# A gated graph network on one core: the first step takes its input products first, and small reorderings at both ends

## Chip, core and metric

The kernel runs on one core of one Trainium2 chip. Its time is the device time in microseconds; the median over several executions is given. A profile is one execution recorded by the hardware profiler, with its own time.

## What is computed

128 graphs of 128 nodes with 128 features. The input is normalised and cut at zero, three layers of a gated recurrent cell follow, and the input is added at the end:

```
h = max(layernorm(x), 0)
A = (adj != 0)
for i in range(3):
    m    = h @ weight[i]
    aggr = A^T @ m                      # per graph
    gi, gh = aggr @ w_ih.T + b_ih, h @ w_hh.T + b_hh
    r = sigmoid(i_r + h_r);  z = sigmoid(i_z + h_z)
    n = tanh(i_n + r * h_n)
    h = (1 - z) * n + z * h
out = x + h
```

## The kernel before

Four graphs side by side make a tile of 128 x 512 numbers (a "quad"). Four tiles are a batch, and there are 8 batches. A step is one layer of one tile, so a batch has 12 steps: tiles 0 to 3 of layer 0, then of layer 1, then of layer 2. The whole run has 96 steps; batches 1 to 5 go through a loop in steady order, the head (batch 0 and a part of the next) and the tail are written out.

Values are kept as a high and a low half in f16. A product is therefore three matmuls: high by high, high by low, low by high (`product`, L332 to L337). The weight of a layer is multiplied into `w_ih` once at the start (`fold`), for three layers into three PSUM tiles; the folded weights, split in two, are `wgi`. In one step TensorE does six products: the state's and the input's share of r, of z and of n (`whh` by `hT`, `wgi` by `aggT`), which is 18 matmuls of 512 columns, and the aggregation (`aggregate`, L351) of the following step, 8 small ones.

Around TensorE every step is a relay. ScalarE copies the aggregate's high half out of PSUM (`agg_hi`, L504), VectorE subtracts it for the low half (`agg_lo`, L674). Sigmoid r (L508) leads to the reset `n = (n + b) * r` on VectorE (L723), after which the input's n product is added onto it; sigmoid z (L513) and tanh (L518) lead to the new state (VectorE L710, L718, GpSimd L892 for z * h). The state is split in two (ScalarE L524, GpSimd L873) and SyncE's DMA transposes it (L269) into `nat`, from which the next layer's aggregation reads. That transpose lies four steps ahead of its use.

In the head the order of each engine is written out by hand. ScalarE: `head_relu`, `head_first_tile` (four pieces, L488), `whh_hi`, `wgi_hi(0)`, the four norm pieces of tile 1 (L456), `agg_hi(0, 0)`, `head_first_hi(1)` (L500), the two copies of folded weights, and then norms of tile 2 around the first sigmoid r. VectorE: statistics (L754), moments (L646), the low halves of tile 0 (L768), the split of `whh` (L778), the cast of the adjacency (`head_cast`, L661), and so on; GpSimd: the inverse deviations (L833, L835), shifts (L839, L843), `first_h32` (L847), the cast of tile 3 (L867). SyncE issues loads and transposes in one queue; each waits in its place.

Every engine works strictly in its own written order, and semaphores order the engines against one another. The low half of tile 2 (`head_first_lo(2)`) and then `agg_lo(0, 1)` stand in this order in VectorE's list; ScalarE has `head_first_hi(2)` and then `agg_hi(0, 1)`. In the last step of all, z, n and the state are done in two halves of 256 columns, to shorten the chain behind the last matmul; sigmoid r is done whole.

Of the kernel before, what the change touches and what calls it, by code (L numbers as in the profile page):

```python
# [5 lines left out]
P = 128  # L6
QUAD = 4
# [40 lines left out]

XT_LOAD_AT = (1, 2, 3, 4)


# [33 lines left out]
def gnn_program(nc, x, x_t, adj, packed, out):  # L85
# [10 lines left out]
    with ExitStack() as ctx:  # L96
# [6 lines left out]
        def sem(name):  # L103
# [74 lines left out]
            sem("warm_made"), sem("relu_made"), sem("head_zero"), sem("head_normed"),  # L178
            sem("head_hi"), sem("head_lo"))
        head_mean, mean_negated, next_split, head_hidden, fold_copied = sem("head_mean"), sem("mean_negated"), sem("next_split"), sem("head_hidden"), sem("fold_copied")  # L180

# [12 lines left out]
        def folded(l):  # L194
            return (fold_ps, z_ps, normed_ps[:, 0, :])[l][:, 0:GATES * P]

# [47 lines left out]
        def _(sp):  # L244
# [36 lines left out]
            def slot(kind, b, t):  # L281
                if new := due(X_LOAD_AT, kind, b, t):
                    load_x(*new)
                if new := due(ADJ_LOAD_AT, kind, b, t):
                    sp.wait_ge(adj_ready[new[1]], new[0])
                    load_adj(*new)
                if live(kind, t - 1) and last_layer(t - 1):
                    store(kind, b, t - 1)
                if new := due(FIRST_LO_AT, kind, b, t):
                    turn_first(*new)  # L290
                if live(kind, t - 1) and not last_layer(t - 1):
                    turn(b, t - 1)
                if new := due(XT_LOAD_AT, kind, b, t, ahead=0):
                    load_xt(*new)
# [36 lines left out]
        def _(pe):  # L331
# [33 lines left out]
            def hidden_n(kind, b, t):  # L365
                l, j = layer_tile(t)
                wait(pe, h_ready, steps_to(b, t - 2))
                if kind == HEAD and t == 1:

                    pe.wait_ge(adj_ready[1], 1)  # L370
                if final(kind, t):
                    for part in range(2):
                        product(half_n(part), whh, hT[:, l, j, :, half(part)], 2)
                else:
                    product(n_ps[:, t % 2, :], whh, hT[:, l, j], 2)

            def slot(kind, b, t, late=False, first=False):

                if live(kind, t):
                    l, j = layer_tile(t)  # L380
                    agg = aggT[:, t % 2]
                    pe.wait_ge(agg_lo_ready, steps_to(b, t))
                    product(r_ps[:, :], wgi[:, l], agg, 0, first=False).then_inc(r_made, 1)
                    if first:
                        product(n_ps[:, t % 2, :], whh, hT[:, l, j], 2).then_inc(head_hidden, 1)
                        pe.wait_ge(fold_copied, 1)
                    wait(pe, z_ready, steps_to(b, t - 1))
                    if final(kind, t):
                        for part in range(2):
                            product(half_z(part), whh, hT[:, l, j, :, half(part)], 1, last=False)  # L390
                            product(half_z(part), wgi[:, l], agg[:, :, half(part)], 1, first=False).then_inc(z_made, 1)
                    else:
                        product(z_ps[:, :], whh, hT[:, l, j], 1, last=False)
                if live(kind, t + 1):
                    aggregate(kind, b, t + 1)
                if live(kind, t) and not final(kind, t):
# [35 lines left out]
            fold(2)  # L432
            pe.wait_ge(wlo_ready, 1)
            hidden_r(0, 0)
            pe.wait_ge(wlo_ready, 2)
# [17 lines left out]
        def _(act):  # L453
# [29 lines left out]
            def head_first_tile():  # L483
                act.wait_ge(relu_made, QUAD)
                act.wait_ge(rstd_ready, 1)
                for q in range(QUAD):
                    cols = slice(q * P, (q + 1) * P)
# [18 lines left out]
            def r_sigmoid(b, t):  # L506
                act.wait_ge(r_made, steps_to(b, t))
                nc.scalar.activation(r_buf[:, t % 2, :], r_ps[:, :], ACT.Sigmoid,  # L508
                                     bias=bias_rz[:, 0:1], scale=1 / WSCALE).then_inc(r_ready, 1)

            def z_sigmoid(b, t):
# [25 lines left out]
            def slot(kind, b, t):  # L537
                if live(kind, t):
                    r_sigmoid(b, t)
# [46 lines left out]
            wgi_hi(0)  # L586
            for q in range(QUAD):
                head_norm(1, q)
            agg_hi(0, 0)
            head_first_hi(1)  # L590
            copy_folded(1)
            copy_folded(2)
            act.wait_ge(fold_copied, 2)
            head_norm(2, 0)
            head_norm(2, 1)
            act.wait_ge(bias_ready, 2)
            r_sigmoid(0, 0)
            head_norm(2, 2)
            head_norm(2, 3)
            head_first_hi(2)  # L600
            agg_hi(0, 1)
            z_sigmoid(0, 0)
# [30 lines left out]
        def _(dve):  # L633
# [43 lines left out]
            def last_reset(b, t, part):  # L677
                dve.wait_ge(r_ready, steps_to(b, t))
                nc.vector.scalar_tensor_tensor(half_n(part), half_n(part), bias_hn[:, :], r_buf[:, t % 2, half(part)],
# [67 lines left out]

            def head_stats(j):
                if j >= 2:
                    dve.wait_ge(x_loaded[j], 16)  # L750
                for q in range(QUAD):
# [3 lines left out]
                done.then_inc(stats_made, 1)  # L755

# [4 lines left out]
            def head_minus_mean():  # L761
                dve.wait_ge(moments_ready, 1)
                nc.vector.tensor_scalar(shift[:, 0, :], mean_var[:, 0, :, 0], -1.0, None, ALU.mult).then_inc(head_mean, 1)

            def head_first_tile_lo(q):
                cols = slice(q * P, (q + 1) * P)
                dve.wait_ge(head_hi, q + 1)
                nc.vector.scalar_tensor_tensor(nat[:, 0, 0, 1, cols], x_nat[:, 0, cols], rstd[:, 0, q:q + 1],  # L768
                                               nat[:, 0, 0, 0, cols], ALU.mult, ALU.subtract).then_inc(head_lo, 1)

            def head_first_lo(j):
                dve.wait_ge(head_hi, parts_to(j))
                nc.vector.tensor_tensor(nat[:, 0, j, 1, :], normed_ps[:, j % 2, :], nat[:, 0, j, 0, :],
# [16 lines left out]
            head_moments(1)  # L790
            for q in range(QUAD):
                head_first_tile_lo(q)
            split_lo(0, whh, w_raw[:, WHH_AT:WHH_AT + GATES * P])
            head_cast(0)
            nc.vector.tensor_tensor(bias_rz[:, :], w_raw[:, BIAS_AT:BIAS_AT + 2],
                                    w_raw[:, BIAS_AT + GATES:BIAS_AT + GATES + 2], ALU.add).then_inc(bias_ready, 1)
            nc.vector.tensor_scalar(bias_hn[:, :], w_raw[:, BIAS_AT + GATES + 2:BIAS_AT + GATES + 3], WSCALE, None,
                                    ALU.mult).then_inc(bias_ready, 1)
            head_stats(2)
            head_moments(2)  # L800
            split_wgi()
            agg_lo(0, 0)
            head_first_lo(1)
            head_cast(1)
            head_stats(3)
            head_moments(3)
            dve.wait_ge(bias_ready, 2)
            dve.wait_ge(head_hidden, 1)
            reset(0, 0)
            dve.wait_ge(wlo_ready, 2)  # L810
            nc.vector.memset(fold_ps[:, :], 0.0).then_inc(zero_made, 1)
# [18 lines left out]
        def _(pool):  # L830
# [96 lines left out]
            inverse_std(0, 0)  # L927
            for j in (1, 2):
                inverse_std(0, j)
                shifted(0, j)  # L930
            first_h32(0, 0)
            inverse_std(0, TILES - 1)
            shifted(0, TILES - 1)
            first_h32(0, 1)
            times_state(HEAD, 0, 0)
            head_cast(3)
            first_h32(0, 2)
            times_state(HEAD, 0, 1)
            state_lo(0, 0)
            times_state(HEAD, 0, 2)  # L940
            state_lo(0, 1)
# [41 lines left out]
```

## Time and profile before

| what | value |
|---|---|
| time, median of 3 runs | 434.18 us (433.92 to 434.4) |
| the profiled execution | 433.97 us |
| its span, first to last instruction | 432.2 us |
| TensorE (PE) busy | 424.9 us, 98% |
| VectorE (DVE), ScalarE (ACT), GpSimd (POOL) busy | 329.8, 343.1, 344.0 us |
| granted TensorE clock | 1.00 throughout |

An engine's busy time is the time in which an instruction of it runs; a share of the span is an average over parts that have different limits. The profiled execution's own time lies 1.8 us above its span and 0.21 us below the median.

### The profile page before, as it was taken

How to read it: one execution, taken by the hardware profiler on the slowest of the kernel's cores; microseconds unless marked ns; L12 is line 12 of the kernel's file. 1: busy time of each engine (PE TensorE's matmuls, PEld its weight loads, DVE VectorE, ACT ScalarE, POOL GpSimd, SP SyncE). 2: the span in 40 equal slices, each digit the busy share in tenths (PEclk: the TensorE clock that was granted, in tenths of full speed). 3: DMA queues.
4: the chain of work that ended last, by engine and by line, in shares of the span. 5: the costliest groups of instructions: out<-in, count | busy, mean ns of one | idle time of the engine just before them, and what ended most of it. 6: DMA issues, size and time to landing. Idle time of an engine off the chain costs nothing.

```text
span 432.2 us, 8308 instructions
## 1 busy us (share of the span) xinstructions
PE 424.9 (98%) x2530; PEld 215.6 (50%) x2530; DVE 329.8 (76%) x706; ACT 343.1 (79%) x621; POOL 344.0 (80%) x373
## 2 busy tenths in 40 slices
PE   8999999999999999999999999999999999999996
PEld 3445555555454545454545454545454545454543
DVE  7868898778777778787878777878787778676665
ACT  6978987888788877888878887888877888776764
POOL 3988798778987799868998689886899778976465
PEclk9999999999999999999999999999999999999999
DMA  7598553885458843586436863368542874334432
GB/s 209 141 192 219 107 139 89 194 208 97 121 81 226 171 111 95 132 211 152 111 103 148 215 138 101 97 166 218 107 116 77 192 210 80 99 95 104 94 76 73
DMA packets 120981, 59.59 MB, mean 138 GB/s; under 512 B 103552, under 2 KB 104832, under 8 KB 120960
## 3 DMA queue, kind: packets, MB, share of 16 engines
q1 hardware_dynamic: 120096, 58.48, 56.4%
q10 hardware_dynamic: 864, 0.86, 0.6%
q8 instruction: 10, 0.16, 0.2%
q14 instruction: 11, 0.09, 0.1%
HBM read 25.76 MB, written 8.39 MB: 79 GB/s over the span
## 4 chain that ended last, share of the span: by engine, by line
PE 92%; DVE 2%; POOL 2%; DMA 2%; issue 1%; ACT 1%; SPq 0%; DVEq 0%; POOLq 0%
PE agg_ps L351 10%; PE r_ps L337 9%; PE r_ps L336 9%; PE r_ps L335 9%; PE n_ps L336 9%; PE n_ps L335 9%; PE n_ps L337 9%; PE z_ps L336 9%; PE z_ps L335 9%; PE z_ps L337 9%; DMA nat<-hT 1%; POOL h L847 1%; DMA x_nat<-in_x 1%; DVE stats L754 0%; ACT x_nat L480 0%
## 5 line engine op out<-in xcount | busy, mean ns | idle before, releaser
L892 POOL TENSOR_TENSOR p_buf<-z_buf,h 128x512 f32<-128x512 f32 x96 | 121.2, 1262 | 5.5 <-ACT z_buf L513 4.2
L710 DVE SCALAR_TENSOR_TENSOR n_ps<-z_buf,n_ps 128x512 f32<-128x512 f32 x95 | 66.1, 696 | 74.8 <-ACT n_ps L518 74.4
L873 POOL TENSOR_TENSOR hT<-h,hT 128x512 f16<-128x512 f32 x64 | 74.1, 1157 | 59.5 <-ACT hT L524 58.7
L518 ACT ACTIVATE n_ps<-n_ps,w_raw 128x512 f32<-128x512 f32 x95 | 62.9, 662 | 44.1 <-PE n_ps L337 44.1
L508 ACT ACTIVATE r_buf<-r_ps,bias_rz 128x512 f32<-128x512 f32 x96 | 66.0, 687 | 24.6 <-PE r_ps L337 21.5
L674 DVE TENSOR_TENSOR aggT<-agg_ps,aggT 128x512 f16<-128x512 f32 x96 | 65.9, 686 | 16.3 <-ACT aggT L504 16.1
L723 DVE SCALAR_TENSOR_TENSOR n_ps<-n_ps,bias_hn,r_buf 128x512 f32<-128x512 f32 x95 | 71.6, 754 | 0.8 <-ACT r_buf L508 0.5
L718 DVE TENSOR_TENSOR h<-p_buf,n_ps 128x512 f32<-128x512 f32 x94 | 64.5, 686 | 4.2 <-POOL p_buf L892 1.0
L513 ACT ACTIVATE z_buf<-z_ps,bias_rz 128x512 f32<-128x512 f32 x95 | 65.0, 684 | 1.6
L351 PEld LDWEIGHTS agg_ps<-adj,nat 128*128 128x128 f16 x768 | 50.8, 98 | 24.2 <-DMA nat<-hT 1.2
L504 ACT ACTIVATE aggT<-agg_ps 128x512 f16<-128x512 f32 x96 | 56.3, 587 | 7.5 <-PE agg_ps L351 6.8
L351 PE MATMUL agg_ps<-adj,nat 128*128 128x128 f16 x768 | 58.6, 219 | 1.0 <-DMA nat<-hT 0.7
L456 ACT ACTIVATE normed_ps<-x_nat,shift,rstd 128x128 f32<-128x128 f32 x124 | 55.8, 455 | 0.6 <-POOL shift L843 0.6
L881 POOL TENSOR_TENSOR x_out<-h,x_out 128x512 f32<-128x512 f32 x30 | 38.1, 1269 | 6.3 <-DVE h L718 6.3
L524 ACT ACTIVATE hT<-h 128x512 f16<-128x512 f32 x64 | 39.8, 622 | 3.5 <-DVE h L718 3.4
L847 POOL TENSOR_TENSOR h<-hT 128x512 f32<-128x512 f16 x32 | 37.1, 1158 | 0.0
L335 PE MATMUL n_ps<-aggT,wgi 128*128 128x512 f16 x96 | 36.3, 378 | 0.2 <-DVE n_ps L723 0.2
L335 PE MATMUL r_ps<-hT,whh 128*128 128x512 f16 x96 | 36.4, 379 | 0.1
L335 PE MATMUL r_ps<-aggT,wgi 128*128 128x512 f16 x96 | 36.4, 379 | 0.0
L336 PE MATMUL r_ps<-aggT,wgi 128*128 128x512 f16 x96 | 36.4, 379 | 0.0
L337 PE MATMUL r_ps<-aggT,wgi 128*128 128x512 f16 x96 | 36.4, 379 | 0.0
L337 PE MATMUL r_ps<-hT,whh 128*128 128x512 f16 x96 | 36.4, 379 | 0.0
(118 smaller groups left out, 813.8 us busy)
## 6 DMA issues: line engine op xcount, KB each, us to landing
adj_raw<-in_adj SPq DMA_DIRECT2D x32, 256.0 KB, 3.0
x_out<-in_x_t SPq DMA_DIRECT2D x32, 256.0 KB, 2.9
out<-x_out SPq DMA_DIRECT2D x31, 256.0 KB, 2.2
x_nat<-in_x SPq DMA_DIRECT2D x29, 256.0 KB, 2.9
nat<-hT SPq DMA_TRANSPOSE x64, 3.1
hT<-nat SPq DMA_TRANSPOSE x32, 3.1
w_raw<-in_packed SPq DMA_DIRECT2D x1, 256.0 KB, 4.7
x_nat<-in_x ACTq DMA_DIRECT2D x1, 256.0 KB, 5.5
```

The costliest lines, as they stand in the source:

```text
L335: nc.tensor.matmul(ps, w[:, 0, cols], h[:, 0, :], start=first, stop=False, skip_group_check=onto)
L336: nc.tensor.matmul(ps, w[:, 0, cols], h[:, 1, :], start=False, stop=False, skip_group_check=onto)
L337: return nc.tensor.matmul(ps, w[:, 1, cols], h[:, 0, :], start=False, stop=last, skip_group_check=onto)
L351: last = nc.tensor.matmul(agg_ps[:, q * P:(q + 1) * P], nat[:, l, j, part, q * P:(q + 1) * P], adj16[:, j, q, :], start=(part == 0), stop= ...
L508: nc.scalar.activation(r_buf[:, t % 2, :], r_ps[:, :], ACT.Sigmoid, bias=bias_rz[:, 0:1], scale=1 / WSCALE).then_inc(r_ready, 1)
L513: nc.scalar.activation(z_buf[:, t % 2, :], z_ps[:, :], ACT.Sigmoid, bias=bias_rz[:, 1:2], scale=1 / WSCALE).then_inc(z_ready, 1)
L674: nc.vector.tensor_tensor(aggT[:, t % 2, 1, :], agg_ps[:, :], aggT[:, t % 2, 0, :], ALU.subtract).then_inc(agg_lo_ready, 1)
L710: nc.vector.scalar_tensor_tensor(n_ps[:, p, :], z_buf[:, p, :], 1.0, n_ps[:, p, :], ALU.subtract, ALU.mult).then_inc(q_ready, 1)
L718: nc.vector.tensor_tensor(target, p_buf[:, p, :], n_ps[:, p, :], ALU.subtract).then_inc(h_ready, 1)
L723: nc.vector.scalar_tensor_tensor(n_ps[:, t % 2, :], n_ps[:, t % 2, :], bias_hn[:, :], r_buf[:, t % 2, :], ALU.add, ALU.mult).then_inc(rgh_ ...
L873: nc.gpsimd.tensor_tensor(hT[:, l + 1, j, 1, :], h32[:, l + 1, j, :], hT[:, l + 1, j, 0, :], ALU.subtract).then_inc(lo_ready, 1)
L892: made = nc.gpsimd.tensor_tensor(p_buf[:, p, cols], z_buf[:, p, cols], h32[:, l, j, cols], ALU.mult)
```

## The change

In the first step of the program TensorE takes the input's share of r and z first, and then the state's share of r, n and z. The second folded weight moves to another PSUM tile, since z's is now written earlier. ScalarE, VectorE, GpSimd and SyncE get other orders in the head: VectorE makes the high half of tile 0's fourth graph, in place of ScalarE; the cast of tile 0's adjacency moves ahead of the split of `whh`; the cast of tile 1 moves from VectorE to GpSimd; tile 2's statistics are divided around the split of `wgi` and the aggregate's low half; its norm pieces go behind sigmoid r; `agg_hi(0, 1)` goes ahead of `head_first_hi(2)`. In batch 0 the loads of the transposed input are issued in slots 4 to 7 in place of 1 to 4. The last step's sigmoid r is done in two halves.

```diff
+FIRST_XT_LOAD_AT = (4, 5, 6, 7)
...
         def folded(l):
-            return (fold_ps, z_ps, normed_ps[:, 0, :])[l][:, 0:GATES * P]
+            return (fold_ps, n_ps[:, 0, :], normed_ps[:, 0, :])[l][:, 0:GATES * P]
...
-                if new := due(XT_LOAD_AT, kind, b, t, ahead=0):
+                if kind == HEAD and t < STEPS:
+                    if t in FIRST_XT_LOAD_AT:
+                        load_xt(0, FIRST_XT_LOAD_AT.index(t))
+                elif new := due(XT_LOAD_AT, kind, b, t, ahead=0):
                     load_xt(*new)
...
                 if kind == HEAD and t == 1:
 
-                    pe.wait_ge(adj_ready[1], 1)
+                    pe.wait_ge(adj_ready[0], 1)
...
                     pe.wait_ge(agg_lo_ready, steps_to(b, t))
-                    product(r_ps[:, :], wgi[:, l], agg, 0, first=False).then_inc(r_made, 1)
                     if first:
+
+                        product(r_ps[:, :], wgi[:, l], agg, 0, last=False)
+                        product(z_ps[:, :], wgi[:, l], agg, 1, last=False)
+                        pe.wait_ge(first_T_ready[j], 16)
+                        product(r_ps[:, :], whh, hT[:, l, j], 0, first=False).then_inc(r_made, 1)
+                        pe.wait_ge(fold_copied, 1)
                         product(n_ps[:, t % 2, :], whh, hT[:, l, j], 2).then_inc(head_hidden, 1)
-                        pe.wait_ge(fold_copied, 1)
-                    wait(pe, z_ready, steps_to(b, t - 1))
-                    if final(kind, t):
+                        product(z_ps[:, :], whh, hT[:, l, j], 1, first=False).then_inc(z_made, 1)
+                    else:
+                        product(r_ps[:, :], wgi[:, l], agg, 0, first=False).then_inc(r_made, 1)
+                        wait(pe, z_ready, steps_to(b, t - 1))
...
             fold(1)
             fold(2)
-            pe.wait_ge(wlo_ready, 1)
-            hidden_r(0, 0)
             pe.wait_ge(wlo_ready, 2)
             slot(HEAD, 0, 0, late=True, first=True)
...
+            def last_r(b, t):
+                act.wait_ge(r_made, steps_to(b, t))
+                for part in range(2):
+                    nc.scalar.activation(r_buf[:, t % 2, half(part)], r_ps[:, half(part)], ACT.Sigmoid,
+                                         bias=bias_rz[:, 0:1], scale=1 / WSCALE).then_inc(r_ready, 1)
...
             head_first_tile()
             whh_hi()
             wgi_hi(0)
-            for q in range(QUAD):
-                head_norm(1, q)
+            head_norm(1, 0)
+            head_norm(1, 1)
             agg_hi(0, 0)
+            head_norm(1, 2)
+            head_norm(1, 3)
             head_first_hi(1)
             copy_folded(1)
             copy_folded(2)
             act.wait_ge(fold_copied, 2)
-            head_norm(2, 0)
-            head_norm(2, 1)
             act.wait_ge(bias_ready, 2)
             r_sigmoid(0, 0)
-            head_norm(2, 2)
-            head_norm(2, 3)
+            for q in range(QUAD):
+                head_norm(2, q)
+            agg_hi(0, 1)
             head_first_hi(2)
-            agg_hi(0, 1)
             z_sigmoid(0, 0)
...
+            def head_last_graph_hi():
+
+                dve.wait_ge(warm_made, 1)
+                dve.wait_ge(relu_made, QUAD)
+                dve.wait_ge(rstd_ready, 1)
+                cols = slice((QUAD - 1) * P, TILE)
+                nc.vector.scalar_tensor_tensor(nat[:, 0, 0, 0, cols], x_nat[:, 0, cols], rstd[:, 0, QUAD - 1:QUAD],
+                                               aggT[:, 1, 1, 0:P], ALU.mult, ALU.max).then_inc(head_last_hi, 1)
...
             head_moments(1)
-            for q in range(QUAD):
+            head_last_graph_hi()
+            for q in (QUAD - 1, *range(QUAD - 1)):
                 head_first_tile_lo(q)
+            head_cast(0)
             split_lo(0, whh, w_raw[:, WHH_AT:WHH_AT + GATES * P])
-            head_cast(0)
...
-            head_stats(2)
-            head_moments(2)
+            head_stats(2, 0)
             split_wgi()
             agg_lo(0, 0)
+            head_stats(2, 1)
+            head_moments(2)
             head_first_lo(1)
-            head_cast(1)
             head_stats(3)
-            head_moments(3)
             dve.wait_ge(bias_ready, 2)
             dve.wait_ge(head_hidden, 1)
             reset(0, 0)
+            head_moments(3)
             dve.wait_ge(wlo_ready, 2)
             nc.vector.memset(fold_ps[:, :], 0.0).then_inc(zero_made, 1)
             head_first_lo(2)
...
             inverse_std(0, 0)
-            for j in (1, 2):
-                inverse_std(0, j)
-                shifted(0, j)
+            inverse_std(0, 1)
+            shifted(0, 1)
+            head_cast(1)
+            inverse_std(0, 2)
+            shifted(0, 2)
             first_h32(0, 0)
             inverse_std(0, TILES - 1)
             shifted(0, TILES - 1)
+            times_state(HEAD, 0, 0)
             first_h32(0, 1)
-            times_state(HEAD, 0, 0)
             head_cast(3)
-            first_h32(0, 2)
             times_state(HEAD, 0, 1)
             state_lo(0, 0)
+            first_h32(0, 2)
```

## Rows read from the trace of the kernel before

**Rows 1.** Stretch of the middle: us, busy by engine (instructions), clock, DMA share, GB/s

```profile
88.00:140.00 52.00, 52.00 (x313) 26.51 (x312) 40.39 (x87) 42.29 (x76) 43.55 (x46) 1.00 0.64 143
```

**Rows 2.** Timeline, 6 to 12.5 us: start, us, engine, line, op, out<-in, count

```profile
6.18 1.01 POOL L835 TENSOR_TENSOR rstd<-var_eps,minus_half 128x4 f32<-128x4 f32 x1
6.43 1.23 DVE L768 SCALAR_TENSOR_TENSOR nat<-x_nat,rstd,nat 128x128 f16<-128x128 f32 x4 [0.61 <-ACT nat L488]
...
7.68 1.34 SPq L262 DMA_TRANSPOSE hT<-nat  x1
...
8.20 0.68 DVE L661 TENSOR_TENSOR adj<-adj_raw,n_ps 128x512 f16<-128x512 int32 x1
...
9.82 0.38 DVE L646 BATCH_NORM_AGGREGATE mean_var<-stats 128x2 f32<-128x6 f32 x4
...
10.56 0.68 DVE L674 TENSOR_TENSOR aggT<-agg_ps,aggT 128x512 f16<-128x512 f32 x1
...
10.97 0.38 PE L335 MATMUL r_ps<-hT,whh 128*128 128x512 f16 x1
...
11.88 0.20 POOL L843 TENSOR_TENSOR shift<-shift,rstd 128x4 f32<-128x4 f32 x1
...
12.04 0.38 PE L337 MATMUL r_ps<-aggT,wgi 128*128 128x512 f16 x1
```

**Rows 3.** DMA issues of tile 0's and tile 1's adjacency: KB each, us to landing

```profile
adj_raw<-in_adj SPq DMA_DIRECT2D x1, 256.0 KB, 5.2
...
adj_raw<-in_adj SPq DMA_DIRECT2D x1, 256.0 KB, 5.6
```

**Rows 4.** Timeline, 12.9 to 16.6 us

```profile
12.96 0.67 ACT L508 ACTIVATE r_buf<-r_ps,bias_rz 128x512 f32<-128x512 f32 x1
...
13.53 0.83 ACT L456 ACTIVATE normed_ps<-x_nat,shift,rstd 128x128 f32<-128x128 f32 x2
...
14.39 0.60 ACT L500 ACTIVATE nat<-normed_ps 128x512 f16<-128x512 f32 x1
...
14.89 0.59 ACT L504 ACTIVATE aggT<-agg_ps 128x512 f16<-128x512 f32 x1
...
15.63 0.68 DVE L674 TENSOR_TENSOR aggT<-agg_ps,aggT 128x512 f16<-128x512 f32 x1
...
16.59 0.38 PE L335 MATMUL r_ps<-aggT,wgi 128*128 128x512 f16 x1
```

**Rows 5.** Timeline, 17.8 to 28 us; idle before and releaser in brackets

```profile
17.82 1.94 POOL L867 TENSOR_SCALAR adj<-adj_raw 128x512 f16<-128x512 int32 x1
...
19.38 0.39 PE L335 MATMUL n_ps<-aggT,wgi 128*128 128x512 f16 x1 [0.23 <-DVE n_ps L723]
...
20.85 1.26 POOL L892 TENSOR_TENSOR p_buf<-z_buf,h 128x512 f32<-128x512 f32 x1
...
23.34 1.23 SPq L269 DMA_TRANSPOSE nat<-hT  x1
...
27.81 0.62 PE L351 MATMUL agg_ps<-adj,nat 128*128 128x128 f16 x8 [0.69 <-DMA nat<-hT]
```

**Rows 6.** DMA view: transposes of the page, of 23.34 with its packet, of 146.51

```profile
nat<-hT SPq DMA_TRANSPOSE x64, 3.1
...
nat<-hT SPq DMA_TRANSPOSE x1, 4.4
...
q8 instruction: 1, 0.02, 60.1%
...
hT<-nat SPq DMA_TRANSPOSE x1, 5.0
```

**Rows 7.** Timeline of the last step, 426.5 to 427.5 us

```profile
426.55 0.47 ACT L530 ACTIVATE z_buf<-z_ps,bias_rz 128x256 f32<-128x256 f32 x1
...
427.10 0.73 POOL L892 TENSOR_TENSOR p_buf<-z_buf,h 128x256 f32<-128x256 f32 x1 [0.35 <-ACT z_buf L530]
427.17 0.28 PE L335 MATMUL n_ps<-aggT,wgi 128*128 128x256 f16 x1
```

More of the change, by code:

```diff
@@ L179, in gnn_program @@
             sem("head_hi"), sem("head_lo"))
+        head_last_hi = sem("head_last_hi")
         head_mean, mean_negated, next_split, head_hidden, fold_copied = sem("head_mean"), sem("mean_negated"), sem("next_split"), sem("head_hidden"), sem("fold_copied")
@@ L382, in slot @@
                     pe.wait_ge(agg_lo_ready, steps_to(b, t))
-                    product(r_ps[:, :], wgi[:, l], agg, 0, first=False).then_inc(r_made, 1)
                     if first:
-                        product(n_ps[:, t % 2, :], whh, hT[:, l, j], 2).then_inc(head_hidden, 1)
-                        pe.wait_ge(fold_copied, 1)
-                    wait(pe, z_ready, steps_to(b, t - 1))
-                    if final(kind, t):
+                        product(r_ps[:, :], wgi[:, l], agg, 0, last=False)
[3 more added lines that the diff above has]
+                        pe.wait_ge(fold_copied, 1)
+                        product(n_ps[:, t % 2, :], whh, hT[:, l, j], 2).then_inc(head_hidden, 1)
+                        product(z_ps[:, :], whh, hT[:, l, j], 1, first=False).then_inc(z_made, 1)
+                    else:
+                        product(r_ps[:, :], wgi[:, l], agg, 0, first=False).then_inc(r_made, 1)
+                        wait(pe, z_ready, steps_to(b, t - 1))
+                    if first:
+                        pass
+                    elif final(kind, t):
                         for part in range(2):
@@ L395, in slot @@
                     aggregate(kind, b, t + 1)
-                if live(kind, t) and not final(kind, t):
+                if live(kind, t) and not final(kind, t) and not first:
                     product(z_ps[:, :], wgi[:, l], agg, 1, first=False).then_inc(z_made, 1)
@@ L485, in head_first_tile @@
                 act.wait_ge(rstd_ready, 1)
-                for q in range(QUAD):
+                for q in range(QUAD - 1):
                     cols = slice(q * P, (q + 1) * P)
@@ L537, in slot @@
             def slot(kind, b, t):
-                if live(kind, t):
+                if final(kind, t):
+                    last_r(b, t)
+                elif live(kind, t):
                     r_sigmoid(b, t)
@@ L677, in last_reset @@
             def last_reset(b, t, part):
-                dve.wait_ge(r_ready, steps_to(b, t))
+                dve.wait_ge(r_ready, steps_to(b, t) + part)
                 nc.vector.scalar_tensor_tensor(half_n(part), half_n(part), bias_hn[:, :], r_buf[:, t % 2, half(part)],
@@ L746, in slot, with head_stats @@
                     cast_adj(*new)
-            def head_stats(j):
+            def head_stats(j, part=None):
                 if j >= 2:
                     dve.wait_ge(x_loaded[j], 16)
-                for q in range(QUAD):
+                for q in range(QUAD) if part is None else (2 * part, 2 * part + 1):
                     if j == 0 or (j == 1 and q % 2 == 0):
@@ L754, in head_stats @@
                     done = nc.vector.bn_stats(stats[:, j % 2, q, :], x_nat[:, j, q * P:(q + 1) * P])
-                done.then_inc(stats_made, 1)
+                if part != 0:
+                    done.then_inc(stats_made, 1)
             def head_moments(j):
@@ L763, in head_minus_mean @@
                 nc.vector.tensor_scalar(shift[:, 0, :], mean_var[:, 0, :, 0], -1.0, None, ALU.mult).then_inc(head_mean, 1)
+            def head_last_graph_hi():
[5 more added lines that the diff above has]
+                                               aggT[:, 1, 1, 0:P], ALU.mult, ALU.max).then_inc(head_last_hi, 1)
             def head_first_tile_lo(q):
                 cols = slice(q * P, (q + 1) * P)
-                dve.wait_ge(head_hi, q + 1)
+                if q + 1 < QUAD:
+                    dve.wait_ge(head_hi, q + 1)
+                else:
+                    dve.wait_ge(head_last_hi, 1)
                 nc.vector.scalar_tensor_tensor(nat[:, 0, 0, 1, cols], x_nat[:, 0, cols], rstd[:, 0, q:q + 1],
@@ L771, in head_first_lo @@
             def head_first_lo(j):
-                dve.wait_ge(head_hi, parts_to(j))
+                dve.wait_ge(head_hi, parts_to(j) - 1)
                 nc.vector.tensor_tensor(nat[:, 0, j, 1, :], normed_ps[:, j % 2, :], nat[:, 0, j, 0, :],
@@ L790, in _ @@
             head_moments(1)
-            for q in range(QUAD):
+            head_last_graph_hi()
+            for q in (QUAD - 1, *range(QUAD - 1)):
                 head_first_tile_lo(q)
+            head_cast(0)
             split_lo(0, whh, w_raw[:, WHH_AT:WHH_AT + GATES * P])
-            head_cast(0)
             nc.vector.tensor_tensor(bias_rz[:, :], w_raw[:, BIAS_AT:BIAS_AT + 2],
```

## The prediction

> **What bounds the kernel now.** I first read the table of stretches. In the middle of the run TensorE is busy for all of its 52 us, at the full granted clock of 1.00 (the 2.4 GHz level) [rows 1]. There TensorE works through a fixed list of products without a hole, so nothing in that part can give or cost time, and every hole in TensorE's row outside it counts in full. I looked for the holes in the timeline, at both ends, where the diff works as well. Times without a name are us from the span's start.
>
> At the start the reader sees one hand-ordered relay. ScalarE makes the high half of tile 0 in four pieces, VectorE the low half until 7.66, SyncE issues the transpose at 7.68, VectorE casts the adjacency at 8.20, and VectorE's low half of the aggregate ends at 10.56 + 0.68 = 11.24 [rows 2]. TensorE's first state product starts at 10.97, and products follow each other by (12.04 - 10.97)/5 = 0.214 us [rows 2]. From there to 27 TensorE has two holes: about 0.40 at 19.38 (TensorE's last z product of step 1 leaves room from 18.98 on and the n product waits for the reset; the row itself says 0.23 behind a modelled end), and one before the aggregation of step 4 at 27.81, which waits for the transpose that SyncE issued at 23.34 [rows 5]. The row gives 0.69 idle behind a modelled end; counted by the 0.215 spacing TensorE could have gone on at 26.97, so it is 0.84. After that there is none until the last step.
>
> The list of DMA issues then shows that this transpose took 4.4 us to land where the median of 64 is 3.1, with one 16 KB instruction packet (queue q8) at 25.2, in the middle of its data [rows 6]. Of the transposes of the run, three had such a packet in their data phase; they took 4.4 to 5.0 us, the first and the last of them stand in [rows 6]. I call this the collision. The packets come about every 20 us, at a fixed place in an instruction stream; only TensorE issues enough instructions for that, which is my reading and no row's.
>
> **The change, step by step.**
>
> *Tile 0 (saves little).* The fourth graph's high half moves from ScalarE to VectorE. VectorE waits for rstd and relu until about 5.95 and then does one more piece of about 0.31 (1.23 for four) [rows 2], but does not wait for ScalarE's fourth. The low halves end at about 7.33 in place of 7.66. The transpose goes out 0.3 earlier and lands at 10.5. The cast now comes ahead of the split of whh, but tile 0's adjacency lands only at 2.60 + 5.2 = 7.80 [rows 3], so it runs 7.84 to 8.52 (before 8.20 to 8.88). Aggregation 8.57 to 9.19, ScalarE's copy 9.23 to 9.81. On VectorE stand behind the cast: split 0.48, two bias operations 0.14, two statistics 0.43, split of wgi 0.44, so the low half of the aggregate runs 9.92 to 10.60.
>
> There is a rule that speaks against this. The Trainium skill (SBUF, State Buffer; Who interferes with whom) says that a VectorE operation with two SBUF inputs and a GpSimd operation that reads SBUF hold one port pair in turn, the loser waiting for the whole of the other. The new operation has two SBUF inputs and would start beside GpSimd's pow. In the trace four such operations began at 6.43 while the pow ran 6.18 to 7.19 [rows 2], so I take no wait here.
>
> *First step on TensorE (starts 0.3 earlier, delivers r later).* All 18 products stay. The first is now the input's r, released at 10.60, so TensorE starts at about 10.66, 0.3 ahead of 10.97. But r needs nine products in place of six (the input's z comes between): r is complete at 10.66 + 8 x 0.215 + 0.38 = 12.76, against 12.42. Sigmoid r 12.80 to 13.47, reset to 14.27; TensorE reaches the n product at 14.39, no hole. The state's products for step 1 wait for the second transpose: its low half on VectorE moves behind half of the statistics and the moments, 11.30 to 11.98, so it lands at about 12.0 + 3.1 = 15.1 and TensorE goes on at 15.2 (before 15.30). So far the change is 0.1 ahead.
>
> *ScalarE's orders (the term that decides).* Before, two of tile 2's four norm pieces ran ahead of sigmoid r, which started at 12.96, and the other two at 13.53, then the high half at 14.39, the aggregate's copy at 14.89, and VectorE's low half of it at 15.63 [rows 4]. Now all four stand behind sigmoid r. They begin at 12.80 + 0.57 = 13.37 (tile 2's moments end at 11.38 and GpSimd needs 1.9 from there, as 9.82 + 0.38 to 12.08 in [rows 2]: the same 13.3). GpSimd's cast of tile 1 is covered: its data land at 3.54 + 5.6 = 9.14 [rows 3], the cast takes 1.94 [rows 5] and ends at 11.1. Four pieces by 0.385 give 14.91 for the aggregate's copy, as before. But the high half of tile 2 now comes behind that copy: 14.91 + 0.49 = 15.40, ending at 15.99. VectorE's order has not changed: it does tile 2's low half first and the low half of the aggregate after it. So the copy that ScalarE moved forward waits in VectorE's queue: 16.03, then 16.63 to 17.31. TensorE takes the input's r of step 1 at 17.36 where it took it at 16.59 [rows 4]: 0.77 late, standing idle from 16.49. Behind it are sigmoid z (15.9 for 15.37) and tanh.
>
> *Through steps 1 to 3.* Sigmoid r 18.21, the new state 18.55, reset 19.16 to 19.91, n product 19.97 against 19.38: the hole there shrinks from 0.40 to 0.23, 0.59 stays. TensorE then runs through and reaches the aggregation of step 4 at 26.97 + 0.58 = 27.55. Its transpose: sigmoid z of step 1 ends at 21.32, so GpSimd's product starts at 21.4 for 20.85 [rows 5], the low half of the state ends 0.56 later, and SyncE issues at 23.9. The loads of x_t that stood behind this transpose (24.61 and on) move to slots 4 to 7; two loads of x remain behind it. Landing is bounded from both sides: 3.1 us gives 27.0, earlier than TensorE itself, thus 27.55 (gain 0.26); 4.4 us gives 28.3, thus 28.37 (loss 0.56). TensorE and transpose have moved by nearly the same, 0.58 and 0.56, so a packet tied to TensorE's stream comes at 25.8, inside data that run from about 25.05 to 26.5. I take 4.4 and +0.56. Moving the loads is priced at nothing: they were issued 1.2 us behind the transpose on the same queue, and most of the 64 transposes have a load behind them and still make the median of 3.1 [rows 6]; if the three loads were after all what made it 4.4, this is the case of the missed collision below. The later transposes have the same shift as TensorE.
>
> *Last r in halves (costs 0.1).* TensorE's hole of 0.16 before the n product at 427.17 shrinks by 0.15 since the first reset starts 0.2 earlier. But ScalarE now spends about 2 x 0.35 for 0.57, so sigmoid z slips from 426.55 to 426.60 or, with the full durations of 0.47 and 0.45, to 426.7 or a little more. GpSimd had been waiting for just that sigmoid and works back to back until 429.38, and the last result waits for it [rows 7]. The gain on tanh disappears in VectorE's row of four half operations. Bounds +0.05 and +0.15; I take +0.1.
>
> **The sum.** 0.56 + 0.1 = +0.66 against the profiled execution, 433.97 (span 432.2): 434.63. The median of the runs is 0.21 above it, so 434.84, said as 434.8. A change under 0.2% (0.87 us) is not told from none here, so this is "same".
>
> **The rivals.**
> *The collision is missed.* If the packet comes outside the data, the transpose takes 3.1 and TensorE sets the time: -0.26 + 0.1 = -0.16, 434.0. For it: 61 of 64 transposes; against: both move alike, and the margin to either side is 0.7.
> *The first step pays as meant (faster, the other side).* If VectorE got the aggregate of step 1 by 15.8, TensorE would keep its 0.1 lead, the hole of 0.40 would close, and without the collision so would that of 0.84: -1.2, 433.0. Decided by whether the low half of the aggregate ends before 16.5. Against it is the order in VectorE's code, behind four norms and two copies, 17.3.
> *Port wait (slower).* VectorE's new piece held until GpSimd's pow ends at 7.2 makes the low halves end at 8.4, the cast 0.56 later, and all from sigmoid r on 0.5 later: +1.15, 435.3. That is what the rule named above would do; the rows speak against it.
> *The hand-off slips further (slower).* If the two copies or POOL's chain slip by 0.3 more (a wider gap than I counted at five hand-overs), the transpose lands at 28.6 and beyond: +1.0, 435.2. It decides from a landing at 28.6.
>
> **How the numbers follow.** Forecast 50%, its own range 434.5 to 435.05. Collision missed 24%. Faster as meant 7%. Port wait 5%, further slip 14%. Half of the missed collisions lie above 433.9. Range 433.7 to 435.3, which leaves out the fast rival, a little of the missed collision and the worst of the slips. Faster 0.08, same 0.73, slower 0.19.
>
> **What would show it.** First product near 10.7; sigmoid r near 12.8, norm pieces behind it; VectorE's low half of the aggregate of step 1 starting near 16.6 behind the low half of tile 2, TensorE idle 0.7 to 0.9 before 17.4; the transpose of step 0's state issued near 23.9; the aggregation of step 4 at 28.4 with the collision, 27.5 without; no hole until the last step; the last result 0.1 later. Wrong if VectorE's low half is ready before 16.5, or if a hole appears in the middle.

## The result: 0.26% slower, inside the range but not the likeliest case

The changed kernel took 435.14 us (median of 11 runs, 433.72 to 435.55) against 433.92 us before (11 runs, 433.07 to 434.4). The ratio is 1.0026 with a 95% interval of 1.0016 to 1.0035, about +1.1 us. I had said +0.66, with "no change that can be told" at 0.73. By the line of 0.2% that I drew there this is slower, which had 0.19.

The page of the changed kernel, part 1 (busy time, share, instructions): TensorE does the same 2530 matmuls, within 0.4 us of the same busy time. The profiled execution took 435.49 us, 1.52 more than the one before.

```profile
PE 425.3 (98%) x2530; PEld 215.5 (50%) x2530; DVE 329.3 (76%) x706; ACT 342.8 (79%) x621; POOL 345.8 (80%) x374
```

The timeline of the changed kernel, 8 to 30 us, lets one lay the head beside [rows 2, 4, 5]. The columns are as there, and "..." marks lines left out here and in all that follows.

```profile
8.36 0.69 DVE L682 TENSOR_TENSOR adj<-adj_raw,n_ps 128x512 f16<-128x512 int32 x1
...
11.24 0.38 PE L340 MATMUL r_ps<-aggT,wgi 128*128 128x512 f16 x1 [0.17 <-DVE aggT L695]
...
13.47 0.69 ACT L521 ACTIVATE r_buf<-r_ps,bias_rz 128x512 f32<-128x512 f32 x1 [0.98 <-PE r_ps L342]
...
14.05 1.60 ACT L468 ACTIVATE normed_ps<-x_nat,shift,rstd 128x128 f32<-128x128 f32 x4
...
15.59 0.58 ACT L517 ACTIVATE aggT<-agg_ps 128x512 f16<-128x512 f32 x1
...
16.07 0.58 ACT L513 ACTIVATE nat<-normed_ps 128x512 f16<-128x512 f32 x1
...
16.68 0.69 DVE L808 TENSOR_TENSOR nat<-normed_ps,nat 128x512 f16<-128x512 f32 x1 [0.76 <-ACT nat L513]
...
17.29 0.68 DVE L695 TENSOR_TENSOR aggT<-agg_ps,aggT 128x512 f16<-128x512 f32 x1
...
18.02 0.39 PE L340 MATMUL r_ps<-aggT,wgi 128*128 128x512 f16 x1 [0.80 <-DVE aggT L695]
...
22.08 1.27 POOL L928 TENSOR_TENSOR p_buf<-z_buf,h 128x512 f32<-128x512 f32 x1 [0.49 <-ACT z_buf L532]
...
24.57 1.23 SPq L271 DMA_TRANSPOSE nat<-hT  x1
...
29.27 0.62 PE L356 MATMUL agg_ps<-adj,nat 128*128 128x128 f16 x8 [0.90 <-DMA nat<-hT]
```

Three things are to be seen. ScalarE's copy of step 1's aggregate ends at 16.17, and VectorE is idle at that moment, but its next entry is tile 2's low half, which waits (0.76) for the ScalarE operation behind the copy. TensorE starts step 1's r product 1.43 later than before. And the first product comes at 11.24, later than before and not earlier.

The transpose issued at 24.57 is that of step 0's state, on which the aggregation of step 4 waits. Its DMA issue (us to landing), and the instruction packet at 26.5 (packets, MB, share of a window of 0.1 us):

```profile
nat<-hT SPq DMA_TRANSPOSE x1, 4.7
...
q8 instruction: 1, 0.02, 77.1%
```

The distance from TensorE's first product to step 1's r product is 6.78 (before: 16.59 - 10.97 = 5.62), and from there to the aggregation of step 4 it is 11.25 (before 11.22). The first distance hardly depends on when the first loads land, which differs by a microsecond and more from one execution to the next (five profiles with the changed orders have 6.78 or 6.79), so I use such distances below. From the aggregation of step 4 to the last step's r product all 14 profiles have 397.22 to 397.24 us. So what a profiled execution gains or loses against another lies ahead of that aggregation, but for less than 0.1 us in the last step. The 1.52 us are 0.27 for the first product, 1.16 to step 1's r product, 0.03 to the aggregation and 0.06 at the end.

### The profile page after: what moved, and what is told of

Its sections match the earlier page's. It is cut to its first block, busy times and chain, and to the rows that moved or that the text cites. A ratio compares the mean times of both kernels' runs of the same rounds, so it can differ in the third digit from the quotient of the medians.

```text
span 433.7 us, 8308 instructions
## 1 busy us (share of the span) xinstructions
PE 425.3 (98%) x2530; PEld 215.5 (50%) x2530; DVE 329.3 (76%) x706; ACT 342.8 (79%) x621; POOL 345.8 (80%) x374
## 4 chain that ended last, share of the span: by engine, by line
PE 92%; DMA 2%; ACT 2%; DVE 1%; POOL 1%; issue 0%; SPq 0%; POOLq 0%; DVEq 0%; ACTq 0%
PE agg_ps L356 10%; PE r_ps L340 9%; PE r_ps L342 9%; PE r_ps L341 9%; PE z_ps L342 9%; PE z_ps L340 9%; PE z_ps L341 9%; PE n_ps L342 9%; PE n_ps L340 9%; PE n_ps L341 9%; DMA adj_raw<-in_adj 1%; DMA nat<-hT 1%; ACT normed_ps L468 1%; POOL p_buf L928 0%; ACT r_buf L521 0%
## 5 line engine op out<-in xcount | busy, mean ns | idle before, releaser
L340 PE MATMUL r_ps<-hT,whh 128*128 128x512 f16 x96 | 36.4, 379 | 0.0
L341 PE MATMUL r_ps<-hT,whh 128*128 128x512 f16 x96 | 36.4, 379 | 0.0
L342 PE MATMUL r_ps<-hT,whh 128*128 128x512 f16 x96 | 36.4, 379 | 0.0
```

The costliest lines, as they stand in the source:

```text
L340: nc.tensor.matmul(ps, w[:, 0, cols], h[:, 0, :], start=first, stop=False, skip_group_check=onto)
L341: nc.tensor.matmul(ps, w[:, 0, cols], h[:, 1, :], start=False, stop=False, skip_group_check=onto)
L342: return nc.tensor.matmul(ps, w[:, 1, cols], h[:, 0, :], start=False, stop=last, skip_group_check=onto)
```

## Experiments

Each kernel was timed in five rounds beside the kernel before, whose medians in the three series were 433.90 (e1 to e4), 433.77 (e5 to e8) and 433.86 (e9 to e12). The brackets give the ratio to it and its 95% interval. The changed kernel itself was not timed again. Three of its variants keep the two orders of step 1's aggregate as they are (e3, e4 and e9 below, 434.89 to 434.93, ratios 1.0019 to 1.0025), and serve to compare with.

**One list against the other (two runs, e1 and e5).**

```diff
 # e1: VectorE of the changed kernel      # e5: ScalarE of the changed kernel
-            head_first_lo(2)
             agg_lo(0, 1)
+            head_first_lo(2)
...
-            agg_hi(0, 1)
             head_first_hi(2)
+            agg_hi(0, 1)
```

> The changed kernel with two lines of VectorE's list swapped: the low half of step 1's aggregate ahead of the low half of tile 2. Theory (order mismatch is the largest term): TensorE's idle time before step 1's r product falls from 0.8 to about 0.1 us or less, the state transpose of step 0 goes out 0.4 to 0.9 us earlier, and the time is 0.4 to 0.9 us below the changed kernel, 434.3 to 434.7. Rival (the loss comes from the late first loads and the port, not from this order): no change against the changed kernel, 435.1.

> The changed kernel with ScalarE's old order of two operations: the high half of tile 2 first, then the copy of step 1's aggregate. VectorE's list stays. Theory (mismatch of the two lists): the high half ends 0.5 us sooner, VectorE stops waiting sooner, step 1's aggregate is ready 0.5 us sooner, TensorE's idle time there falls from 0.8 to 0.3, and up to 0.5 us of the time comes back, about 434.6. Rival (the mismatch costs nothing at the end, since the transpose of step 0's state sets the time): no change against the changed kernel, about 435.0.

Measured: 434.32 (1.0010, 0.9999 to 1.0021) and 434.22 (1.0009, 0.9998 to 1.0021). The timeline of the first, then of the second:

```profile
11.51 0.38 PE L340 MATMUL r_ps<-aggT,wgi 128*128 128x512 f16 x1 [0.18 <-DVE aggT L695]
...
15.86 0.58 ACT L517 ACTIVATE aggT<-agg_ps 128x512 f16<-128x512 f32 x1
...
16.47 0.69 DVE L695 TENSOR_TENSOR aggT<-agg_ps,aggT 128x512 f16<-128x512 f32 x1 [0.28 <-ACT aggT L517]
17.08 0.68 DVE L808 TENSOR_TENSOR nat<-normed_ps,nat 128x512 f16<-128x512 f32 x1
...
17.33 0.38 PE L340 MATMUL r_ps<-aggT,wgi 128*128 128x512 f16 x1
...
20.41 0.39 PE L340 MATMUL n_ps<-aggT,wgi 128*128 128x512 f16 x1 [0.53 <-DVE n_ps L744]
```

```profile
10.95 0.38 PE L340 MATMUL r_ps<-aggT,wgi 128*128 128x512 f16 x1 [0.17 <-DVE aggT L695]
...
17.37 0.39 PE L340 MATMUL r_ps<-aggT,wgi 128*128 128x512 f16 x1 [0.43 <-DVE aggT L695]
```

With its own list turned, VectorE takes the copy 0.03 us after it ends. The distance from first product to step 1's r product falls from 6.78 to 17.33 - 11.51 = 5.82 with VectorE's list turned, and to 6.42 with ScalarE's. So the mismatch of the two lists costs 0.96 of the 1.16 there. Not all of it reaches the end: with VectorE's list turned, the hole before step 1's n product (20.41) grew from 0.19 to 0.69, and to the aggregation of step 4 it is 17.24 from the first product, where the kernels with the mismatch have 17.72 to 18.03. In time, either cure took the kernel from 0.26% above the kernel before to about 0.10%, some 0.7 us, or 0.4 to 0.7 us against e3, e4 and e9. The intervals overlap a little, so a gain is likely and its size is rough. The rivals, that this order costs nothing, had 435.0 and 435.1 and fell.

**Sixteen idle instructions in TensorE's stream (two runs, e2 on the kernel before and e3 on the changed one).**

```diff
+            for _ in range(16):
+                pe.sem_inc(pad, 1)
             pe.wait_ge(wih_loaded, 16)
```

> The kernel before with 16 semaphore increments that nobody waits for, put into TensorE's stream where it waits for the first weights. They cost no time there and move every 16 KB instruction packet of TensorE some 1.2 us earlier. Theory (collision of packet and transpose): the packet comes near 24.0, ahead of the transpose's data, the transpose issued near 23.3 lands after 3.1 us and not 4.4, the hole of 0.84 us before the aggregation of step 4 closes, 433.1. Rival (the loads of x_t behind the transpose, or chance, made it 4.4): landing time and hole stay, time unchanged at 433.9.

> The changed kernel with the same 16 increments. Theory (collision): the transpose of step 0's state lands after 3.1 us in place of 4.7, the aggregation of step 4 starts as soon as TensorE is free, 0.9 to 1.1 us earlier, about 434.1. Rival (later hand-offs alone made the time): no change, 435.1.

Measured: 434.42 (1.0006, 0.9997 to 1.0014) and 434.93 (1.0020, 1.0011 to 1.0029). In both the theory's time (433.1 and 434.1) did not come, and the rival's, no change, did. The profiles say more. In the kernel before the packet left the transpose (to 21.9):

```profile
nat<-hT SPq DMA_TRANSPOSE x1, 3.0
```

It landed after 3.0 and the hole closed, but this execution's first weights and adjacency landed about a microsecond late (the adjacency after 6.4 for 5.2), so the span was the same 432.2. In the changed kernel the packet stayed in the transpose, 1.9 us behind its issue, and that took 4.5. So a packet inside the data does go with a slow transpose, but its moment doesn't follow TensorE's stream as I had read it.

This second profile serves as a twin of the changed kernel: the 16 instructions cost it nothing that shows, and its x loads landed early. Its timeline:

```profile
6.02 0.35 DVE L796 SCALAR_TENSOR_TENSOR nat<-x_nat,rstd,aggT 128x128 f16<-128x128 f32 x1
6.23 1.01 POOL L874 TENSOR_TENSOR rstd<-var_eps,minus_half 128x4 f32<-128x4 f32 x1
6.41 1.14 DVE L805 SCALAR_TENSOR_TENSOR nat<-x_nat,rstd,nat 128x128 f16<-128x128 f32 x4
...
7.76 0.52 ACT L584 ACTIVATE whh<-w_raw 128x384 f16<-128x384 f32 x1 [0.81 <-DMA w_raw<-in_packed]
8.06 0.69 DVE L685 TENSOR_TENSOR adj<-adj_raw,n_ps 128x512 f16<-128x512 int32 x1 [0.51 <-DMA adj_raw<-in_adj]
...
10.94 0.38 PE L341 MATMUL r_ps<-aggT,wgi 128*128 128x512 f16 x1 [0.17 <-DVE aggT L698]
```

Two waits for loads stand in the way of tile 0's gain (0.81 for weights, 0.51 for the adjacency). VectorE's new piece is ahead of GpSimd's pow (L874), and its four low halves run beside the pow without waiting for it.

**The last r whole again (e4).**

```diff
-                if final(kind, t):
-                    last_r(b, t)
-                elif live(kind, t):
+                if live(kind, t):
                     r_sigmoid(b, t)
```

> The changed kernel with the last step's sigmoid r done whole again. Theory: sigmoid z starts 0.05 to 0.1 us sooner behind r, and the end comes 0.08 us sooner, too little for the times (435.05) but seen in the distance from the last aggregation to the end. Rival (the halves pay): the end comes 0.1 us later.

Measured: 434.89 (1.0019, 1.0011 to 1.0028). The last step of the changed kernel, then of this one:

```profile
426.94 0.38 PE L342 MATMUL r_ps<-aggT,wgi 128*128 128x512 f16 x1
...
428.64 0.73 POOL L928 TENSOR_TENSOR p_buf<-z_buf,h 128x256 f32<-128x256 f32 x1 [0.43 <-ACT z_buf L549]
...
431.02 0.42 DVE L723 TENSOR_TENSOR x_out<-p_buf,normed_ps 128x256 f32<-128x256 f32 x1 [0.26 <-POOL p_buf L940]
```

```profile
426.49 0.38 PE L342 MATMUL r_ps<-aggT,wgi 128*128 128x512 f16 x1
...
428.11 0.73 POOL L926 TENSOR_TENSOR p_buf<-z_buf,h 128x256 f32<-128x256 f32 x1 [0.36 <-ACT z_buf L549]
...
430.49 0.42 DVE L721 TENSOR_TENSOR x_out<-p_buf,normed_ps 128x256 f32<-128x256 f32 x1
```

From the last r product to the start of the last result it is 4.08 in halves and 4.00 whole. GpSimd starts 1.70 behind that product and not 1.62, and passes it on. The halves cost 0.08 in this pair of profiles. The times can't tell it (434.89 beside 434.93 for e3).

**The loads of x_t alone, on the kernel before (e6).**

> The kernel before with only the loads of the transposed input moved from slots 1 to 4 to slots 4 to 7. Theory (an instruction packet in the transpose's data is what makes it slow): the transpose of step 0's state still takes 4.4 us when a packet falls into its data and 3.1 when not, whatever stands behind it; time 433.9. Rival (the three loads behind it slowed it): 3.1 us with a packet too, the hole of 0.8 closes, 433.1.

Measured: 433.82 (0.9999, 0.9990 to 1.0008). Its transpose of step 0's state, with a packet at 25.2 and none of these loads behind it:

```profile
nat<-hT SPq DMA_TRANSPOSE x1, 4.5
```

The rival fell; moving the loads is worth nothing in time. One thing differs in the two profiles: the next transpose of a state took 4.5 us in the kernel before (issued at 27.22), with no packet behind its issue, and 3.3 here. TensorE had no hole for it.

**TensorE's part alone, on the kernel before (e7).** (The diff is that of TensorE's products and of `folded` above.)

> The kernel before with only TensorE's part of the change: the input's r and z first, then the state's r, n and z, and the second folded weight in the other PSUM tile. Theory: TensorE starts at 11.3 (low half of the aggregate ends at 11.24) and not at 10.97, and r comes after nine products, so sigmoid r starts 0.4 to 0.5 us later and everything to the aggregation of step 4 slips by 0.3 to 0.5: 434.3. Rival (the order is hidden behind the hole before that aggregation): 433.9.

```profile
11.62 0.38 PE L335 MATMUL r_ps<-aggT,wgi 128*128 128x512 f16 x1 [0.49 <-DVE aggT L680]
...
13.82 0.69 ACT L514 ACTIVATE r_buf<-r_ps,bias_rz 128x512 f32<-128x512 f32 x1 [0.57 <-PE r_ps L337]
...
25.70 0.39 PE L335 MATMUL r_ps<-hT,whh 128*128 128x512 f16 x1 [0.64 <-DMA hT<-nat]
```

Measured: median 433.77 (1.0003, 0.9993 to 1.0012). The median is the rival's (433.9) and not the theory's (434.3). Sigmoid r starts 2.20 behind the first product (before 1.99), and the first product comes late, at 11.62. From there to the aggregation of step 4 it is 16.69, and before it was 16.84. The median says little, for the 12 runs fall into two groups with nothing between: six from 433.24 to 433.37 and six from 434.17 to 434.93. In the profiled one (434.46) a transpose, this time that of tile 3, took 4.6 with a packet at 23.2, and that of step 0's state took 3.1. That a packet decides which group a run falls into is my reading; only one run of each kernel has a profile.

**Tile 0 made as before, in the changed kernel (e9).**

```diff
-            head_last_graph_hi()
-            for q in (QUAD - 1, *range(QUAD - 1)):
+            for q in range(QUAD):
                 head_first_tile_lo(q)
-            head_cast(0)
             split_lo(0, whh, w_raw[:, WHH_AT:WHH_AT + GATES * P])
+            head_cast(0)
```

> The changed kernel with tile 0 made as before: all four high halves on ScalarE, the cast behind the split of whh. Theory (the gain of 0.3 that I gave to tile 0 is eaten by the landing of the adjacency, so this part is worth little): the transpose of tile 0 goes out 0.1 to 0.2 us later, the first product comes 0 to 0.4 us later than the 10.94 to 11.24 of the changed kernel, time 435.0 to 435.4. Rival (the high half on VectorE costs there): first product earlier, 434.7.

Measured: 434.93 (1.0025, 1.0016 to 1.0034), close to the theory (435.0 to 435.4), with the first product at 11.14. The tile 0 part of the change is worth nothing that can be measured.

**Step 0's state earlier (on the kernel before, e8, and on the changed one, e10).** ScalarE and GpSimd split this state sooner, so that its transpose goes out sooner. (On the kernel before `first_h32(0, 2)` moves behind `times_state(0, 1)` besides, where the changed kernel has it already.)

```diff
             # ScalarE
+            state_hi(0, 0)
             agg_hi(0, 2)
             z_sigmoid(0, 1)
             tanh(0, 1)
-            state_hi(0, 0)
             # GpSimd, behind head_cast(3)
+            state_lo(0, 0)
             times_state(HEAD, 0, 1)
```

> The kernel before with step 0's state split earlier: ScalarE makes its high half ahead of the aggregate's copy of step 2, GpSimd its low half right behind the cast of tile 3. Theory (the hole before the aggregation of step 4 hangs on when this state's transpose goes out): the transpose is issued near 21.5 in place of 23.3, lands before 26 with or without a packet, the hole of 0.84 closes and about 0.2 come back elsewhere (the reset of step 2 behind the later product on GpSimd): 433.2 to 433.4. Rival (the hole only moves to the next transpose or to the reset): 433.9.

> The changed kernel with step 0's state split earlier, as in the run that did it on the kernel before. Theory (two separate losses: step 1 is late by some 0.9 us, and the transpose with a packet in it adds up to 0.9 more): the hole before the aggregation of step 4 closes, the one before step 1's r product stays at 0.8, about 434.3, and the runs lie close together. Rival (both are one loss): unchanged at 435.0.

On the kernel before: 433.33 us (0.9990, 0.9981 to 0.9999), with 11 runs between 433.21 and 433.78. It is the fastest kernel of the study. Its timeline shows the transpose 1.4 us earlier and no hole before the aggregation of step 4:

```profile
21.94 1.23 SPq L269 DMA_TRANSPOSE nat<-hT  x1
...
27.06 0.61 PE L351 MATMUL agg_ps<-adj,nat 128*128 128x128 f16 x8
```

Its packet had come at 20.3, outside this transpose, so the profile doesn't show what the early issue does when a packet falls into it.

On the changed kernel: 434.59 (1.0018, 1.0009 to 1.0027), where the theory had 434.3 and the rival, one loss and no change, 435.0. The runs did not lie close together (434.18 to 435.69). The waits of TensorE in its head, in us:

```profile
PE r_ps L340 <- DVE aggT L695: 0.8, 1, 0.8
PE n_ps L340 <- DVE n_ps L744: 0.2, 1, 0.2
PE r_ps L340 <- DMA hT<-nat: 0.2, 1, 0.2
```

The hole before the aggregation of step 4 is gone, that of step 1 stays. Here the transpose of step 0's state took 4.2 and still landed 1.8 us ahead of its use. But the aggregation came at 28.84, as in the twin: a packet lay in the transpose of tile 3 (4.7), and small holes before step 2's n product and the r product after it took the delay. The time lies between theory and rival and can't be told from e3, e4 and e9. That the two losses are separate is not shown.

**The change mended (order, early state, whole r; e11).** The edits are those of e1, e10 and e4 together.

> The changed kernel with VectorE's list swapped to match ScalarE's, step 0's state split earlier and the last r whole. Theory: the holes before step 1's r product and before the aggregation of step 4 are both gone; left over is that r comes after nine products, so a hole of up to 0.5 before the n product of step 1; 433.3 to 433.8. Rival (the new first step is better than the old one once its orders match): under 433.2.

```profile
15.98 0.68 ACT L532 ACTIVATE z_buf<-z_ps,bias_rz 128x512 f32<-128x512 f32 x1
...
19.58 0.39 PE L340 MATMUL n_ps<-aggT,wgi 128*128 128x512 f16 x1 [0.52 <-DVE n_ps L742]
...
23.49 0.69 DVE L737 TENSOR_TENSOR h<-p_buf,n_ps 128x512 f32<-128x512 f32 x1 [0.68 <-POOL p_buf L926]
...
24.91 0.39 PE L340 MATMUL n_ps<-aggT,wgi 128*128 128x512 f16 x1 [0.61 <-DVE n_ps L742]
```

Measured: 434.46 (1.0011, 1.0002 to 1.0020), slower than both theories allowed. The two holes named are gone, but two before n products are there, where VectorE's reset comes late; I had allowed for one.

This is the fair comparison for the rest of the change, for the kernel before with the early state (e8) has neither hole and its transpose of step 0's state took 3.1 as here. That one has 0.9990 and this one 1.0011, with intervals that don't meet, so about 0.9 us of the slowdown is there with both named losses gone. From the first product to the aggregation of step 4 it is 17.48 here and 16.27 there: 0.20 of the 1.21 lies ahead of step 1's r product, 0.31 before its n product and 0.71 behind. The first products are at 10.68 and 10.79, but sigmoid z starts at 15.98 here, and in e8 at

```profile
15.18 0.69 ACT L513 ACTIVATE z_buf<-z_ps,bias_rz 128x512 f32<-128x512 f32 x1
```

All four of tile 2's norm pieces stand behind sigmoid r, where ScalarE did two of them ahead of it, and state and reset follow sigmoid z. Before the second hole VectorE waits 0.68 for GpSimd's product, which GpSimd starts 1.1 later than in e8 (22.11 for 21.03), behind a cast of tile 3 that is itself 1.45 later (19.10 for 17.65). So the orders of the norm pieces and of GpSimd's list are the next suspects. No run takes them back, so this cause is read from two profiles and not shown.

**The reset of step 1 earlier** (e12), on the early state: in VectorE's list `reset(0, 1)` goes between the two operations of step 0's new state.

> The kernel before with step 0's state split earlier, and VectorE's reset of step 1 ahead of the last operation of step 0's state, which waits for GpSimd anyway. Theory: TensorE's hole of 0.4 us before the n product of step 1 closes by 0.2 to 0.4, the state comes 0.3 to 0.6 later, which the early transpose can bear: 433.0. Rival (the later state makes a hole elsewhere): 433.3 as without it.

Measured: 433.48 (0.9989, 0.9980 to 0.9998), no gain over 433.33, as the rival had it. Its profiled run (434.76) was the slowest of its 11 and had the latest first product of all, at 12.20, and shows holes of 0.34 at 22.67 and 0.15 at 25.38. Whether these belong to the edit or to the late start stays open.

## Why the prediction was right and where it was wrong

The forecast has the direction and the place right, and its size is short: +0.66 for +1.1. Part of its nearness to the median is luck. I had added 0.21 because the median of three runs, 434.18, lay above the profiled one, and over 11 runs that median is 433.92. Without this term I had 434.6 for 435.14. Against the profiled execution the shortfall is 0.86 (0.66 for 1.52), and nearly all of it lies ahead of the aggregation of step 4, at 29.27 where I had 28.37: 0.58 for the first product, 0.08 to step 1's r product and 0.24 from there.

*TensorE's list, holes alone count:* right. It has no hole from 30 us to the last step, in any of the 14 profiles.

*The order mismatch:* right in place and size. From the first product to step 1's r product I had 17.36 - 10.66 = 6.70, measured 6.78 (twin 6.79). The two orders turned round bring the distance down by 0.96 in one case and 0.36 in the other.

*Tile 0 and the first product:* wrong, and this is the step that failed. I wrote "TensorE starts at about 10.66, 0.3 ahead of 10.97". Six profiles of the changed kernel and its variants with the new tile 0 have 11.24, 10.94, 11.02, 10.95, 11.03 and 11.51, and one, with the adjacency landed at 7.70, has 10.68. So the order can give what I said, but only with an early landing. The gain was counted with the landing of one execution (7.80) and left nothing between cast and load; in the twin the adjacency landed at 8.0 and `whh`'s weights kept ScalarE until 7.76. The old order has 0.4 us of room at this place and the new one none. In the twin this is 0.3 of the 0.47 us by which the aggregation of step 4 came later than I said (28.84 for 28.37); in the profiled execution of the changed kernel the x loads of tile 1 landed a microsecond later besides (VectorE idle 1.03 for them), which makes the 0.58.

*Moving the loads of x_t at nothing, and the last r at +0.1:* right (433.82; 4.08 against 4.00 us, though it can't be told in the times).

*The collision:* right for this execution (packet in the data), a little short in size (4.4 taken, 4.65 measured, which is the 0.24 above) and wrong in its reason. Ten of the 14 profiles have a transpose of 4.4 us or more with a q8 packet 1.9 to 2.7 us behind its issue in the head. But the same stream of TensorE had its packet at 25.3, 25.2 and 20.3 in three kernels (before, e6, e8). What sets the moment stays open. My count of the slow transposes was short as well: the kernel before has one at 27.22 that took 4.5 with no packet behind its issue, so the packet is not the only thing that goes with a slow one.

*The rivals:* "the collision is missed" may be what the fastest runs of the changed kernel show (433.72), which I can't prove. "Pays as meant" did not come. The port wait did not come either. In the twin the new piece ran from 6.02 to 6.37, ahead of the pow and not behind it. The four low halves began at 6.41 with GpSimd's pow running from 6.23 to 7.24, and took 1.14 for the four (1.23 before). By the rule of the Trainium skill (SBUF, State Buffer; Who interferes with whom) these low halves, with two SBUF inputs, would have been held until the pow ended. The trace doesn't agree: they were done at 7.55. "The hand-off slips further" (435.2) is in effect what came, mostly through the first product and not through the hand-overs that I named.

## What to carry to other kernels

When an operation is moved forward in one engine's list, follow its result to the engine that consumes it: if that engine's list still has the old order, the result waits behind the operation that was moved back. A gain in front of a load is to be counted with the spread of the load's landing, not with the one landing in the profile. Where a transfer sometimes takes half as long again, issuing it earlier is worth a try: the early state took 0.10% off the kernel before, with runs within 0.6 us of each other, though on the changed kernel no gain could be told. And when the known losses of a change are cured, set what is left beside the kernel before with the same cure: here 0.9 us were still missing, which the profile of the changed kernel alone had not shown.

## What had not been expected of the hardware

A DMA transpose of 3.1 us took 4.4 to 4.7 us in the head of ten of 14 profiles, where one 16 KB instruction packet came 1.9 to 2.7 us behind its issue. In the changed kernel and its twin almost nothing moved on any of the 16 engines for about 1.2 us, once the transpose's data were through. It is no strict rule: with a packet 2.5 to 2.9 us behind the issue, 18 transposes of these runs took 3.0 to 3.3 and one, in the head of e10, took 4.7. The landing of the first loads differs from run to run: the adjacency of tile 0 took 4.6 to 6.4 us in the 14 profiles, with the same issues ahead of it.
